# Building the table of kept rows: the products with the weights on ACT, and another order of DVE's work

**Profiler page.** The page is one execution under the profiler, slowest core; times in us unless marked ns, Lnnn a source line. Parts: engine busy times, 40 slices in busy tenths (PEclk is TensorE's granted clock), DMA queues, the critical chain, the costliest instruction groups (busy, mean ns, idle before and its releaser), DMA issues. The chain is left out here.

```text
span 3311.0 us, 55017 instructions
## 1 busy us (share of the span) xinstructions
PE 2828.2 (85%) x19056; PEld 2528.2 (76%) x19056; DVE 2349.1 (71%) x5767; ACT 1685.7 (51%) x3514; POOL 1373.0 (41%) x1290
## 2 busy tenths in 40 slices
PE   7874797099999999999999588885989915999997
PEld 5763332099999999999999566664779915999997
DVE  6864564278888888888888567775977767555654
ACT  4752665145444444445454277765977710444443
POOL 7777267623343334333433345521111101555552
PEclk9986898599999999999999899997999958999999
DMA  7842674301221212121210133314756610111110
GB/s 248 239 101 90 185 207 130 102 30 47 66 81 54 75 52 77 60 84 59 78 38 21 41 100 101 110 59 130 237 183 229 228 57 12 37 46 46 43 44 30
DMA packets 146920, 319.30 MB, mean 96 GB/s; under 512 B 66972, under 2 KB 71694, under 8 KB 144000
## 3 DMA queue, kind: packets, MB, share of 16 engines
q1 hardware_dynamic: 80736, 150.44, 15.1%
q0 software_dynamic: 65280, 144.12, 13.5%
q10 hardware_dynamic: 624, 21.18, 1.9%
HBM read 228.61 MB, written 131.81 MB: 109 GB/s over the span
## 5 line engine op out<-in xcount | busy, mean ns | idle before, releaser
L1336 PE MATMUL bank<-moe_w_high,moe_h_high 128*128 128x256 f32 x1600 | 465.2, 291 | 14.1 <-DVE moe_h_low L1302 12.1
L1337 PE MATMUL bank<-moe_w_low,moe_h_high 128*128 128x256 f32 x1600 | 453.1, 283 | 0.0
L1338 PE MATMUL bank<-moe_w_high,moe_h_low 128*128 128x256 f32 x1600 | 453.0, 283 | 0.0
L1118 POOL DMA_INDIRECT scratch_X<-moe_rows,moe_tab x200 | 220.4, 1102 | 559.9 <-DVE moe_rows L1265 511.1
L1187 ACT ACTIVATE moe_h_raw<-bank,moe_b 128x320 f32<-128x320 f32 x640 | 334.9, 527 | 221.6 <-PE bank L1338 216.8
L1336 PE MATMUL bank<-moe_x_high,moe_w_high 128*128 128x320 f32 x1280 | 396.6, 310 | 2.4 <-DVE moe_x_low L1288 2.4
L1337 PE MATMUL bank<-moe_x_low,moe_w_high 128*128 128x320 f32 x1280 | 396.3, 310 | 0.0
L1338 PE MATMUL bank<-moe_x_high,moe_w_low 128*128 128x320 f32 x1280 | 396.2, 310 | 0.0
L1108 POOL DMA_INDIRECT moe_rows<-scratch_X,moe_tab x200 | 252.1, 1260 | 221.5 <-DMA moe_tab<-scratch_moe_table 159.6
L1336 PEld LDWEIGHTS bank<-moe_w_high,moe_h_high 128*128 128x128 f32 x1600 | 306.7, 192 | 20.0 <-DVE moe_h_low L1302 16.3
L1337 PEld LDWEIGHTS bank<-moe_w_low,moe_h_high 128*128 128x128 f32 x1600 | 307.2, 192 | 0.0
(11 more groups left out here) (388 smaller groups left out, 7798.8 us busy)
## 6 DMA issues: line engine op xcount, KB each, us to landing
rt_rows<-scratch_X SPq DMA_DIRECT2D x40, 512.0 KB, 6.9
scratch_D<-moe_zeros SPq DMA_DIRECT2D x40, 512.0 KB
ns_rows<-scratch_X SPq DMA_DIRECT2D x40, 512.0 KB
ns_dd<-scratch_D POOLq DMA_DIRECT2D x40, 512.0 KB, 5.1
nu_rows<-scratch_X SPq DMA_DIRECT2D x40, 512.0 KB, 3.6
out<-nu_base POOLq DMA_DIRECT2D x40, 512.0 KB
moe_w_raw<-in_moe_w SPq DMA_DIRECT2D x16, 1024.0 KB
rt_comp<-in_sh_row SPq DMA_DIRECT2D x80, 128.0 KB
```

Source lines behind the costliest of these rows:

```text
L1118: pool.indirect_dma_start(out=DST, out_offset=bass.IndirectOffsetOnAxis(ap=entry(i, k, j, 0), axis=0), in_=rows[r][:, j, :], in_offset=Non ...
L1336: pe.matmul(out, a[0][sa], b[0][sb], start=start, stop=False)
L1337: pe.matmul(out, a[0][sa], b[1][sb], start=False, stop=False)
L1338: return pe.matmul(out, a[1][sa], b[0][sb], start=False, stop=stop)
```

**Starting point.**

| | before |
|---|---|
| median of three runs, us | 3315.3 |
| profiled execution: own time / span of its trace, us | 3313.12 / 3311.0 |
| PE busy over the span | 2828.2 us, 85% |
| DVE busy over the span | 2349.1 us, 71% |
| ACT busy over the span | 1685.7 us, 51% |
| first comparison of columns begins, us of the span | 2722.93 |
| table moved out of PSUM begins, us of the span | 2795.64 |

**Reference program.**

```python
weights = (x @ wr + br)[..., 0]          # one weight for each of 20,000 nodes
_, idx = top_k(weights, 10000)
sel_idx = idx[:, :9999]                  # the kept rows
...                                      # feed-forward of the kept rows: y
y = y * weights[sel_idx][..., None]
processed = zeros_like(x).at[sel_idx].set(y)
return processed + x
```

**Change tried.** The product of the one-hot of rows with the weights moves from DVE to ACT, as 16 scaled copies of 128x80 for each batch, the weight of each node being the scale of its partition. DVE compares rows first, then columns, then makes the product with the node numbers. PE waits for both engines.

```diff
+        rows_made, weights_made = m.sem("rows_made"), m.sem("weights_made")
...
             # ACT, behind its two copies of weight matrices
+                for n in range(NT // TB):
+                    act.wait_ge(rows_made, n + 1)
+                    for j in range(TB):
+                        last = act.activation(value[n % 2][:, j, 1, :], in_row[n % 2][:, j, :], ACT.Copy, scale=w[:, n * TB + j:n * TB + j + 1])
+                    last.then_inc(weights_made, 1)
...
             # DVE
                     if n >= 2:
                         dve.wait_ge(used, n - 1)
+                    dve.tensor_tensor(in_row[b][:, :, :], over(count[:, 0:MT], TB), each(row[:, t], MT), ALU.is_equal).then_inc(rows_made, 1)
                     dve.tensor_tensor(in_column[b][:, :, :], over(count[:, :], TB), each(column[:, t], P), ALU.is_equal)
-                    then(dve.tensor_tensor(in_row[b][:, :, :], over(count[:, 0:MT], TB), each(row[:, t], MT), ALU.is_equal))
-                    dve.tensor_tensor(value[b][:, :, 0, :], in_row[b][:, :, :], each(node[:, t], MT), ALU.mult)
-                    dve.tensor_tensor(value[b][:, :, 1, :], in_row[b][:, :, :], each(w[:, t], MT), ALU.mult).then_inc(made, 1)
+                    dve.wait_ge(rows_made, n + 1)
+                    dve.tensor_tensor(value[b][:, :, 0, :], in_row[b][:, :, :], each(node[:, t], MT), ALU.mult).then_inc(made, 1)
...
             # PE
                 for n in range(NT // TB):
                     pe.wait_ge(made, n + 1)
+                    pe.wait_ge(weights_made, n + 1)
```

**Estimate beforehand.** DVE was taken to bound the stretch at 6.55 us a batch. Nine periods at 1.3 us give 12 us, the first product starts 0.9 us earlier, start-up and hand-offs cost 2 us: 3315.3 less 11 is 3304 us, range 3299 to 3311.

**After the run.** The kernel needs nearly the same time, 0.33% less.

| | before | after |
|---|---|---|
| median, us | 3319.86 (3306.61 to 3330.43, 20 runs) | 3310.97 (3298.9 to 3321.03, 20 runs) |
| ratio, 95% interval | 1 | 0.9967 (0.9953 to 0.9981) |
| profiled execution: own time / span, us | 3313.12 / 3311.0 | 3310.1 / 3308.3 |
| first comparison to the move out of PSUM, us | 2722.93 to 2795.64: 72.71 | 2733.35 to 2792.48: 59.13 |

The change makes the kernel 0.33% faster, by the ratio 11 us of 3319.86 (6 to 16 us by its interval); the two medians are 8.9 us apart. In the two traces the stretch that it acts on is 13.58 us shorter. The runs of one kernel spread over 22 to 24 us. In the two traces the difference outside the stretch lies ahead of it: it began at 2722.93 us before and at 2733.35 us after, and from its end to the end of the span are 515.4 and 515.8 us.

A forecast was written before the change was run, and what follows sets the result against it.

The forecast's parts named there:

- DVE sets the pace before: In the changed stretch DVE bounds each batch at about 6.55 us, while PE needs 4.61 us.
- about 5.1 us of its work remain: DVE loses a 1.4 us step and the wait for its row comparison, leaving about 5.1 us a batch.
- The idle time of PE that it read: PE idles 2.37 us in a batch of the kernel before, until the weight product is there.
- a copy costs about 340 ns: ACT's 16 copies, scale pointer only: about 340 ns each, overlapped perhaps 0.25 us, 4.0 us a batch; ACT isn't the limit.
- the 110 estimated: Successive ACT instructions overlap by about 0.11 us, from four of mean 654 ns fitting into 2.28 us.
- the 0.02 us added for the read from SBUF: On ACT, reading from SBUF perhaps raises an overlapped copy from 0.23 to 0.25 us.
- a ring sets a new pace of 5.2 us: Row comparison, copies, PE and hand-offs on one buffer take 10.4 us; two buffers give 5.2 us a batch.
- the first product starts 0.9 us earlier: At the start of the stretch, PE's first product begins about 0.9 us earlier.
- starting up and hand-offs take 2 us off the gain: Starting up and the ring's hand-offs cost about 2 us of the gain.
- PE's work behind the last batch stays: At the end of the stretch, PE's work after the last batch is unchanged, so no gain there.
- The sum, 11 us: Whole kernel: 12 us from nine periods, first product about 0.9 us earlier, about 2 us off: 11 us of 3315.3.
- The strongest way to slower: Copies of 654 ns without overlap: ACT needs 10.5 us a batch, total about 3355 us; chance of slower 0.03.

**Why the prediction was right.**

The main cause of the gain is that DVE's fourth instruction in a batch is gone, and that the order hides what replaces it. A batch cost DVE 6.53 us before (2743.35 to 2789.09 are seven batches); after the change a batch takes 5.19 us on average (PE's starts from 2751.44 to 2787.76, seven batches). Over the nine periods between the first and the last batch this gave 11.02 of the 13.58 us by which the stretch became shorter in the trace. Neither half brings the gain alone: with the product on ACT but columns compared first, the stretch took 77.17 us against 72.71 before and the total was the same (ratio 1.0006, 0.9988 to 1.0024); with the new order but both products on DVE it took 70.13 us and the total could not be told from that before (0.9987, 0.9968 to 1.0005); with both it took 59.13 us.

- That DVE sets the pace before, with some 6.55 us a batch, and that about 5.1 us of its work remain: right. They are 6.53 us, and with a third buffer, where DVE waits for nothing, 5.01 us. The idle time of PE that it read, 2.37 us, was that of the third batch alone, just behind the start; in the batches after it PE idled 1.92 us. No term of the sum rests on it.
- That a copy costs about 340 ns and, overlapped, 0.25 us, so 4.0 us a batch: right. It took 346 ns, one every 0.253 us, and 4.14 us a batch. Small errors cancel in it: the overlap is 93 ns and not the 110 estimated, and the 0.02 us added for the read from SBUF, a term that no run shows by itself, made up for that. The Trainium skill, "ScalarE: Activation LUTs", section "What ACT_TABLE_LOAD costs", gives 186 ns plus 0.833 ns an element for an ACTIVATE with immediates, some 93 ns more for each pointer operand, and some 93 ns of overlap between successive ones; an estimate from these figures, for 80 elements and one pointer, is 346 ns, and one every 253 ns. The trace agrees, 346 ns and 253 ns.
- That a ring sets a new pace of 5.2 us, just above DVE: right. On one buffer the row comparison, the copies and PE's products follow each other, 10.4 us in all, and two buffers take turns. The mean period was 5.19 us, DVE waited 0.34 us for PE in every other batch, and with a third buffer those waits went and the period fell to DVE's 5.01 us.
- That the first product starts 0.9 us earlier: right, 0.86 us (6.67 and 5.81 us after the first comparison).
- That starting up and hand-offs take 2 us off the gain: right in its cause, too large in size. PE's first batch runs partly at the low clock (0.70 on average from 2739.1 to 2745.5), and DVE waited 2.18 us for it ahead of its third batch. But the kernel before had such a start as well, with a wait of 0.73 us. Over the first two periods the change lost 1.9 us against its steady pace and the kernel before 0.8, so that 1.1 us are to be taken off.
- That PE's work behind the last batch stays: wrong in this pair of traces, by 1.7 us. The last 16 products took 6.29 us before, at a granted clock of 0.73 in the window, and 4.58 us at 1.00 after. With the new order alone they took 4.62 us behind nearly the same idling as before. One trace of the kernel before can't say how often its last batch loses the clock; whether these 1.7 us belong to the change stays open.
- The sum, 11 us: the ratio gives 11 us (6 to 16). In the traces the terms are 12.1 us for nine steady periods, 0.9 for the first product, 1.1 off for the start and 1.7 for the last batch, 13.6 us. The total's interval can't tell 11 from 13.6 us, so that it came out at 11 is in part luck. The predicted absolute time, 3304 us, is 7 us under the measured 3310.97, which lies at the upper end of the stated range (3299 to 3311). 4.6 us of that are the median that it starts from, 3315.3 us for the kernel before, which over 20 runs was 3319.86; most of the rest is that the two medians are 8.9 us apart and not 11.

The strongest way to slower, copies of 654 ns without overlap, didn't come. The way that lost the gain in a run was another, which the prediction did not name: the copies started late, behind the column comparison. Then the ring is 2.2 us longer, PE idles 3.7 us ahead of every second batch, its granted clock falls to 0.50, and the stretch took 77.17 us.

**What to carry to other kernels.**

Moving an instruction off the engine that sets the pace shortens the period only if the chain that it joins fits: add up what one buffer goes through, divide by the number of buffers, and compare it with each engine's own work in a batch. Then let the producer of what the other engine needs go first, so that the new work runs beside the rest. If the ring comes out within a few per cent of the busiest engine, as here with 5.19 against 5.01 us, a third buffer gives the remainder. The sum of the ring holds only while PE keeps its clock: with the copies started late it came to 12.7 us a round, and 14.1 to 15.6 us were measured.

**What was not expected of the hardware.**

- With the copies started late, PE idled 3.7 us before every second batch, and behind the gap its granted clock was 0.50 for 3 to 6 us of dense products before it rose to 1.00. Three rounds of a buffer with such a gap in them took 14.08, 15.55 and 14.31 us where the same steps at full clock come to 12.7 us. In the mid-stretch of the kernel before, with gaps of 1.92 us, the clock stayed at 1.00 for seven batches on end. The Trainium skill, "TensorE: Matmul & The Clock Gate", Part 1, says that the throttled state is the default and that activity releases it; the trace with the late copies agrees, 0.50 behind the gap and 1.00 after some microseconds of products.
- The same tail of 16 products took 6.29 us in the one trace of the kernel before and 4.6 us in those of the changed kernel, of the new order alone and of three buffers. In the kernel before, the clock was 1.00 through the 1.92 us gap ahead of these products (window 2787.1 to 2789.2) and fell to 0.50 some 0.3 us after they had begun, as it did behind one of the four 3.7 us gaps of the kernel with the late copies (1.00 from 2786.0 to 2787.3, its products from 2786.91 on, and 0.50 from 2787.7). So a full clock at the end of a gap doesn't say that the products behind it run at full clock. What made the difference between the traces isn't settled.
